# Expert rows added to the residual by accumulating DMAs in the last stage of a transformer block

### Which function is being tuned?

```python
x = layernorm(x + attention(x))            # x1
h = x + layer_norm(x, ln1) @ attn_w.T
t = layer_norm(h, ln2).reshape(-1, 128)
top_vals, top_idx = top_k(t @ gate_w.T, 2)
rw = softmax(top_vals)
out = sum over the two experts e of rw[e] * ((silu(t @ gate_proj[e].T) * (t @ up_proj[e].T)) @ down_proj[e].T)
x = layernorm(x + (h + out))
```

### What was edited?

POOL's one addition of h to x1 becomes 64 additions of 64 columns, one in each of the first 64 steps of POOL's loop over expert tiles. The table moe_rows is laid out by choice of expert, then partition, then tile, so that a chunk of two tiles (four rows of 128 in each partition) is contiguous per partition; the output has the same layout and the host puts it back in order. In the last stage there are eight such chunks. POOL issues a DMA for each chunk that adds the first expert rows into x1 in SBUF, then, as each of these has landed, one that adds the second rows. yin, its loads by SP and the additions on POOL and DVE are gone; DVE's statistics, the power, the normalization and the store work by chunk.

```diff
@@ -76,7 +76,7 @@
 
     p = np.arange(P)[:, None, None]
     t = np.arange(TOKEN_TILES)[None, :, None]
-    d = (p + P * t) * TOPK + np.arange(TOPK)[None, None, :]
+    d = (p + P * np.arange(TOPK)[None, None, :]) * TOKEN_TILES + t
     fill = Y_ROWS + np.arange(P)[:, None]
     return np.concatenate([d.reshape(P, -1), fill], axis=1).astype(np.int32)
 
@@ -88,15 +88,19 @@
 NX = 5
 NWR = 4
 NR = 4
+CB = 2
+NCH = B // CB
+NG = CB * NT
+RES = B * NT * D // 64
 
 
 def block_kernel(nc, x, par, con, dst, weights, out):
     x_v = x.rearrange("b (t p) d -> b p t d", p=P)
     w_v = weights.rearrange("p (j n) -> p j n", j=3)
-    out_v = out.rearrange("b (t p) d -> b p t d", p=P)
+    out_v = out.rearrange("p (c g) d -> c p g d", g=NG)
     expert_rows = nc.dram_tensor("expert_rows", [X_ROWS, ROW], F32, kind="Internal").ap()
     moe_rows = nc.dram_tensor("moe_rows", [Y_ROWS, D], F32, kind="Internal").ap()
-    moe_v = moe_rows.rearrange("(b t p k) d -> b p t (k d)", p=P, k=TOPK, t=NT)
+    moe_v = moe_rows.rearrange("(k p c g) d -> k c p (g d)", p=P, k=TOPK, g=NG)
 
     with ExitStack() as ctx:
         def sb(name, shape, dt=F32):
@@ -119,6 +123,8 @@
         bv_wide = sb("bv_wide", [P, P])
         bias_out = sb("bias_out", [P, NT, D])
         mhalf = sb("mhalf", [P, 2 * NT])
+        x1_flat = lambda at: x1_all[:, :, :, :].rearrange("p b t d -> p (b t d)")[:, at]
+        h_flat = lambda at: h_all[:, :, :, :].rearrange("p b t d -> p (b t d)")[:, at]
 
         xin = ring("xin", [P, NT, D], n=NX)
         xT = ring("xT", [P, S])
@@ -196,12 +202,11 @@
         idx = ring("idx", [P, 1], I32, n=RING)
         ysb = ring("ysb", [P, D], n=RING)
 
-        yin = ring("yin", [P, NT, TOPK, D], n=RING)
-        st3 = sb("st3", [P, NT, 6])
-        mv3 = ring("mv3", [P, NT, 2])
-        var3 = ring("var3", [P, NT])
-        rs3 = ring("rs3", [P, NT])
-        shift3 = ring("shift3", [P, NT])
+        st3 = ring("st3", [P, NG, 6])
+        mv3 = ring("mv3", [P, NG, 2])
+        var3 = ring("var3", [P, NG])
+        rs3 = ring("rs3", [P, NG])
+        shift3 = ring("shift3", [P, NG])
 
         banks = [ctx.enter_context(nc.psum_tensor(f"bank{i}", [P, 512], F32)) for i in range(8)]
 
...
-        xr_in, y_sent, y_in, o_sent = sems("xr_in", RING), sems("y_sent", RING), sems("y_in", RING), sems("o_sent", RING)
+        first_in, second_in = sems("first_in", NCH), sems("second_in", NCH)
@@ -324,14 +330,6 @@
                     sp.dma_start(xrow[r][:, :], expert_rows[bass.ds(at, P), :]).then_inc(xr_in[r], 16)
 
             looped_steps(sp, load_rows, MOE_TILES, 0)
-
-            for r in range(RING):
-                sp.wait_ge(y_sent[r], 16 * len(range(r, MOE_TILES, RING)))
-            for b in range(B):
-                if b >= RING:
-                    sp.wait_ge(sm["z_done"], b - RING + 1)
-                sp.dma_start(yin[b % RING][:, :, :, :].rearrange("p t k d -> p t (k d)"), moe_v[b]
-                             ).then_inc(y_in[b % RING], 16)
 
 
         @block.tensor
@@ -609,20 +607,20 @@
 
             looped_steps(act, experts, MOE_TILES, 3)
 
-            def finish(s, live):
-                if live(1):
-                    b = s - 1
-                    act.wait_ge(sm["shift3_done"], b + 1)
-                    act.wait_ge(sm["rs3_done"], b + 1)
-                    for t in range(NT):
-                        A(x1_all[:, b, t, :], x1_all[:, b, t, :], ACT.Identity,
-                          bias=shift3[b % 2][:, t:t + 1], scale=rs3[b % 2][:, t:t + 1]).then_inc(sm["o_done"], 1)
-                    act.wait_ge(sm["o_done"], NT * b + NT)
-                    act.dma_start(out_v[b], x1_all[:, b, :, :]).then_inc(o_sent[b % RING], 16)
-
-            straight_steps(finish, B, 1)
+            def finish(c):
+                act.wait_ge(sm["shift3_done"], c + 1)
+                for g in range(NG):
+                    A(x1_flat(slice((c * NG + g) * D, (c * NG + g + 1) * D)),
+                      x1_flat(slice((c * NG + g) * D, (c * NG + g + 1) * D)), ACT.Identity,
+                      bias=shift3[c % 2][:, g:g + 1], scale=rs3[c % 2][:, g:g + 1]).then_inc(sm["o_done"], 1)
+                act.wait_ge(sm["o_done"], NG * c + NG)
+                act.dma_start(out_v[c], x1_all[:, c * CB:(c + 1) * CB, :, :].rearrange("p b t d -> p (b t) d")
+                              ).then_inc(o_sent[c % RING], 16)
+
+            for c in range(NCH):
+                finish(c)
             for i in range(RING):
-                act.wait_ge(o_sent[i], 16 * (B // RING))
+                act.wait_ge(o_sent[i], 16 * (NCH // RING))
 
 
         @block.vector
@@ -867,32 +865,33 @@
 
             looped_steps(dve, experts, MOE_TILES, 3)
 
-            def finish(s, live):
-                if live(0):
-                    dve.wait_ge(sm["z0_done"], s + 1)
-                    V.tensor_tensor(x1_all[:, s, :, :], x1_all[:, s, :, :], yin[s % RING][:, :, 1, :], ALU.add
-                                    ).then_inc(sm["z_done"], 1)
-                    dve.wait_ge(sm["z_done"], s + 1)
-                    for t in range(NT):
-                        V.bn_stats(st3[:, t, :], x1_all[:, s, t, :]).then_inc(sm["st3_done"], 1)
-                    for t in range(NT):
-                        dve.wait_ge(sm["st3_done"], NT * s + t + 1)
-                        if s >= 2:
-                            dve.wait_ge(sm["shift3_done"], s - 1)
-                        V.bn_aggr(mv3[s % 2][:, t, :], st3[:, t, :]).then_inc(sm["mv3_done"], 1)
-                    dve.wait_ge(sm["mv3_done"], NT * s + NT)
-                    if s >= 2:
-                        dve.wait_ge(sm["rs3_done"], s - 1)
-                    V.tensor_scalar(var3[s % 2][:, :], mv3[s % 2][:, :, 1], EPS, None, ALU.add).then_inc(sm["var3_done"], 1)
-                if live(1):
-                    b = s - 1
-                    dve.wait_ge(sm["rs3_done"], b + 1)
-                    if b >= 2:
-                        dve.wait_ge(sm["o_done"], NT * (b - 1))
-                    V.scalar_tensor_tensor(shift3[b % 2][:, :], mv3[b % 2][:, :, 0], -1.0, rs3[b % 2][:, :],
-                                           ALU.mult, ALU.mult).then_inc(sm["shift3_done"], 1)
-
-            straight_steps(finish, B, 1)
+            def shift(c):
+                dve.wait_ge(sm["rs3_done"], c + 1)
+                if c >= 2:
+                    dve.wait_ge(sm["o_done"], NG * (c - 1))
+                V.scalar_tensor_tensor(shift3[c % 2][:, :], mv3[c % 2][:, :, 0], -1.0, rs3[c % 2][:, :],
+                                       ALU.mult, ALU.mult).then_inc(sm["shift3_done"], 1)
+
+            def finish(c):
+                if c >= 1:
+                    shift(c - 1)
+                dve.wait_ge(second_in[c], 16)
+                for g in range(NG):
+                    V.bn_stats(st3[c % 2][:, g, :], x1_flat(slice((c * NG + g) * D, (c * NG + g + 1) * D))
+                               ).then_inc(sm["st3_done"], 1)
+                for g in range(NG):
+                    dve.wait_ge(sm["st3_done"], NG * c + g + 1)
+                    if c >= 2:
+                        dve.wait_ge(sm["shift3_done"], c - 1)
+                    V.bn_aggr(mv3[c % 2][:, g, :], st3[c % 2][:, g, :]).then_inc(sm["mv3_done"], 1)
+                dve.wait_ge(sm["mv3_done"], NG * c + NG)
+                if c >= 2:
+                    dve.wait_ge(sm["rs3_done"], c - 1)
+                V.tensor_scalar(var3[c % 2][:, :], mv3[c % 2][:, :, 1], EPS, None, ALU.add).then_inc(sm["var3_done"], 1)
+
+            for c in range(NCH):
+                finish(c)
+            shift(NCH - 1)
 
 
         @block.gpsimd
@@ -942,9 +941,6 @@
 
             pool.wait_ge(sm["h_done"], B)
             pool.wait_ge(sm["x1_done"], NT * B)
-            whole = lambda a: a[:, :, :, :].rearrange("p b t d -> p (b t d)")
-            G.tensor_tensor(whole(x1_all), whole(x1_all), whole(h_all), ALU.add).then_inc(sm["res_done"], 1)
-
             last_row = pool.to_reg(Y_ROWS - 1)
 
             def experts(s, r, live):
@@ -964,25 +960,36 @@
                         out=moe_rows[:, :], out_offset=bass.IndirectOffsetOnAxis(ap=idx[r3][:, :], axis=0),
                         in_=ysb[r3][:, :], in_offset=None, bounds_check=last_row, oob_is_err=False
                     ).then_inc(y_sent[r3], 16)
+                if not isinstance(s, int) or s < 64:
+                    at = bass.ds(s * RES, RES)
+                    G.tensor_tensor(x1_flat(at), x1_flat(at), h_flat(at), ALU.add).then_inc(sm["res_done"], 1)
 
             looped_steps(pool, experts, MOE_TILES, 3)
 
-            pool.wait_ge(sm["res_done"], 1)
-
-            def finish(s, live):
-                if live(0):
-                    pool.wait_ge(y_in[s % RING], turn(s, s % RING))
-                    G.tensor_tensor(x1_all[:, s, :, :], x1_all[:, s, :, :], yin[s % RING][:, :, 0, :], ALU.add
-                                    ).then_inc(sm["z0_done"], 1)
-                if live(1):
-                    b = s - 1
```

(41 more changed lines are left out.)

### Where does the old version spend its time?

How to read it: one execution, slowest core, us unless ns; L and a number is a source line. 1 busy time by engine, 2 the same in 40 slices (tenths; PEclk the granted TensorE clock), 3 DMA queues, 4 the chain that set the end, 5 groups by cost and what they waited for, 6 DMA issues and landing times.

```text
span 403.7 us, 9351 instructions
## 1 busy us (share of the span) xinstructions
PE 309.9 (77%) x2041; PEld 268.2 (66%) x2042; DVE 287.6 (71%) x1108; ACT 189.6 (47%) x474; POOL 210.4 (52%) x276
## 2 busy tenths in 40 slices
PE   3999888888765204999999999999999999970000
PEld 2788777776544103888888898988888898860000
DVE  2589999999998725766666666666666666634992
ACT  3887757677643202444444434344443434420552
POOL 0031888788787785243434343444434444354992
PEclk9999999999975555999999999999999999995555
DMA  6610111144511131112111111111111111105871
GB/s 200 198 52 26 42 63 57 54 145 151 198 35 41 47 94 25 41 39 56 42 52 39 52 41 45 50 40 52 39 52 41 45 50 39 42 12 156 213 205 53
DMA packets 33853, 29.52 MB, mean 73 GB/s; under 512 B 4753, under 2 KB 31381, under 8 KB 33696
## 3 DMA queue, kind: packets, MB, share of 16 engines
q1 hardware_dynamic: 24576, 18.36, 16.3%
q0 software_dynamic: 4320, 8.47, 6.1%
q10 hardware_dynamic: 4928, 2.36, 2.0%
HBM read 18.02 MB, written 11.61 MB: 73 GB/s over the span
## 4 chain that ended last, share of the span: by engine, by line
PE 54%; DVE 29%; issue 7%; DMA 4%; POOL 3%; ACT 2%; SPq 0%; DVEq 0%; ACTq 0%; POOLq 0%
PE bank L503 15%; PE bank L465 8%; PE bank L467 8%; PE bank L466 8%; PE bank L493 8%; DVE y L715 2%; DVE rows L673 2%; PE bank L476 2%; DVE x_all L873 2%; POOL expert_rows L913 2%; DVE n L658 2%; DVE st L754 1%; DVE st L721 1%; DVE topi L780 1%; DVE w_lo L769 1%
## 5 line engine op out<-in xcount | busy, mean ns | idle before, releaser
L963 POOL DMA_INDIRECT moe_rows<-ysb,idx x71 | 71.3, 1005 | 35.6 <-issue 18.5
L503 PE MATMUL bank<-wd,hidT 128*128 x568 | 75.4, 276 | 0.7 <-ACT ysb L608 0.6
L913 POOL DMA_INDIRECT expert_rows<-rows,place x64 | 63.4, 990 | 17.9 <-issue 13.9
L859 DVE SCALAR_TENSOR_TENSOR hid<-sg,xrow,bank 128x512 f32<-128x512 f32 x71 | 53.1, 748 | 24.2 <-PE bank L467 22.5
L503 PEld LDWEIGHTS bank<-wd,hidT 128*128 128x128 f32 x568 | 69.0, 192 | 1.4 <-issue 1.3
L608 ACT ACTIVATE ysb<-bank 128x128 f32<-128x128 f32 x71 | 19.8, 278 | 102.6 <-PE bank L503 102.6
L465 PE MATMUL bank<-w_hi,t_hi 128*128 x142 | 62.2, 438 | 3.8 <-DVE t_lo L851 3.8
L959 POOL TENSOR_TENSOR idx<-xrow,zero_i 128x1 int32<-128x1 int32 x71 | 12.7, 180 | 86.9 <-issue 56.9
L849 DVE CAST t_hi<-t 128x128 fp32r<-128x128 f32 x71 | 19.9, 281 | 51.8 <-ACT t L595 51.8
L467 PE MATMUL bank<-w_hi,t_lo 128*128 x142 | 56.5, 398 | 0.0
L466 PE MATMUL bank<-w_lo,t_hi 128*128 x142 | 56.2, 396 | 0.0
(11 more groups left out here) (122 smaller groups left out, 592.7 us busy)
## 6 DMA issues: line engine op xcount, KB each, us to landing
xrow<-expert_rows SPq DMA_DIRECT2D x71, 65.0 KB, 1.8
w_raw<-weights SPq DMA_DIRECT2D x16, 256.0 KB, 3.9
yin<-moe_rows SPq DMA_DIRECT2D x16, 256.0 KB, 3.8
xin<-x SPq DMA_DIRECT2D x16, 128.0 KB, 2.2
wd<-weights SPq DMA_DIRECT2D x1, 2048.0 KB, 9.2
out<-x_all ACTq DMA_DIRECT2D x16, 128.0 KB, 3.3
moe_rows<-ysb,idx POOLq DMA_INDIRECT x71, 2.4
expert_rows<-rows,place POOLq DMA_INDIRECT x64, 2.3
```

Of the source, the lines that this page charges most:

```text
L503: last = mm(banks[7][:, 0:P], hidT[i2][:, c * P:(c + 1) * P], wd[:, bass.ds(w + c * P, P)], start=(c == 0), stop=(c == NC - 1))
L859: V.scalar_tensor_tensor(hid[i2][:, :], sg[i2][:, :], xrow[r1][:, D:D + 1], banks[2 + i2][:, :], ALU.mult, ALU.mult).then_inc(sm["hid_done ...
L913: G.indirect_dma_start(out=expert_rows[:, :], out_offset=bass.IndirectOffsetOnAxis(ap=place[b % NR][:, t, k:k + 1], axis=0), in_=rows[b % ...
L963: G.indirect_dma_start(out=moe_rows[:, :], out_offset=bass.IndirectOffsetOnAxis(ap=idx[r3][:, :], axis=0), in_=ysb[r3][:, :], in_offset=No ...
```

### How long did it take before?

| What | Value |
|---|---|
| Median of three runs | 406.17 us (405.88 to 406.26) |
| Profiled execution, first to last instruction | 403.7 us |
| PE busy | 309.9 us (77%) |
| VectorE (DVE) busy | 287.6 us (71%) |
| POOL busy | 210.4 us (52%) |
| ScalarE (ACT) busy | 189.6 us (47%) |
| Cast t_hi<-t on DVE (L849), mean of 71 | 281 ns |

### What happened to the run time?

Change in run time: +0.72%.

The changed kernel took 409.00 us (408.89 to 409.28) against 406.22 us before: ratio 1.0072, 95% interval 1.0053 to 1.0091. The forecast was 402.0 us. The profiled execution lasted 407.4 us against 403.7.

A forecast was written before the change was run, and what follows sets the result against it. The prediction took POOL's addition to bound the head, and POOL's issuing, then ScalarE's pace, the last stage. Head gain 3.65 us, last stage 34.1 against 33.7: net about 3.3 us, perhaps more; forecast 402.0 us, range 395.5 to 411.

The forecast's parts named there:

- the sign: Whole kernel: predicted faster, with chances 0.67 faster, 0.09 same, 0.24 slower.
- The head: Start of the middle stage: cutting POOL's addition into 64 pieces frees DVE's first cast, gaining about 3.65 us.
- the first complete chunk stands after about 12.8 us: Last stage: eight DMA issues before the first second-row one, at 1.0 us each, and 3.8 us to landing.
- the landing: Last stage: a DMA takes 3.8 us to landing, priced like the indirect DMAs.
- The pace: Last stage: 2.9 us for first statistics, power and shift, then eight chunks at ScalarE's 2.3 us each, 18.4 us.
- The sum: Last stage 34.1 us against 33.7, no gain; with 3.65 us gained at the head, net about 3.3 us.
- direct DMAs that might issue faster than indirect ones: Last stage, POOL's issuing: perhaps a little more gain than the net of about 3.3 us.
- The rival that the prediction named: Last stage: slower accumulating DMAs, 4 MB in 46 us, move the end to about 415 us; slower side's chance 0.24.

### Why was the prediction wrong?

The forecast was 402.0 us, 4.2 us less; measured were 409.0 us, 2.8 more than before. The time lies within the stated range of 395.5 to 411 us, but the sign was wrong.

**Main cause.** The last stage became 6.9 us longer in the traces, because its first chunk of two tiles can be used only 19.0 us after the last scatter was issued, where the first tile before could be used after 5.2 us. POOL issues the adds of the first expert rows of all eight chunks before the first add of second rows, and its one queue was saturated: 2.69 MB, more than ten DMAs of 256 KB, moved at some 181 GB/s before the first chunk was complete. Two runs show both halves of the cause. With only three first adds ahead, and the same DMAs, VectorE's first statistics began 9.2 us after the first issue in place of 16.2, and the kernel took 405.0 us. With copies in place of adds, which leave out the sums, and in the same order, they began after 10.7 us at 291 GB/s, and it took 403.6 us. The kernel before took 405.7 us beside these two runs, and the changed kernel would take an estimated 408.6. How far the two savings overlap is open: no run has both.

**The head: mechanism right, size nearly.** The prediction said that POOL's one addition of h held VectorE's first cast for 3.65 us, and that 64 pieces would cost nothing in the loop. In the trace before, the cast runs from 153.18 to 157.11 and POOL's addition ends at 157.01: a cast that elsewhere takes 0.23 us lasted 3.93 and ended 0.1 us after the addition. In the trace after it takes 0.23 us. The Trainium skill says in "SBUF — State Buffer", section "Who interferes with whom", that VectorE and GpSimd share a pair of ports which casts, among others, can use, and that whoever issues first holds the pair for its whole instruction while the other is blocked. The trace agrees. With the addition cut up and the last stage left as it was the kernel took 402.5 us where the kernel before took 405.7, ratio 0.992. In the changed kernel PE's first multiplication by an expert's weights began 3.69 us earlier, and the last scatter was issued 3.23 us earlier. Part of the lead went in the first tiles, in which PE worked longer at the lower clock: it began at 153.89 and the granted clock was 0.50 (1.2 GHz) to 158 us and on average 0.74 over 158 to 160, where before it had begun at 157.58 and the clock was 0.50 to 160 and on average 0.90 over 160 to 162, and 1.00 (2.4 GHz) from then on. At the third cast the lead was 3.68 us, at the fourth 2.61; why some 0.6 us of it came back later is not shown. Then POOL's first add started 2.78 us after the last scatter's issue, where SP's first load had started after 2.22, so 2.67 of the 3.65 us reached the start of the last stage.

**The step that failed: "the first complete chunk stands after about 12.8 us".** It priced the nine DMAs up to that chunk by POOL's issuing, 1.0 us each, and then one landing of 3.8 us, as that of a plain load. Measured were 16.2 us, 3.4 more. The term that failed is the landing. POOL began the ninth issue only 4.54 us after the first, and this DMA then took 11.64 us to land, not 3.8. The prediction took a landing time from loads of which at most four were in flight, and laid it on a queue that was being filled faster than it emptied: POOL issued eleven in 9.82 us, 0.89 each, and at 181 GB/s a DMA of 256 KB needs 1.45 us. That the sum missed by no more than 3.4 us is luck: the issues were priced some 4.5 us too dear and the landing 7.8 us too cheap.

**The pace.** The prediction had a first turn of 2.9 us and then ScalarE's 2.3 us a chunk, 21.3 us in all. Measured were 22.45 us, with a first turn of 2.7 us and then 2.58 us a chunk, and ScalarE did not set this pace: VectorE waited for POOL's power before it began the next chunk, so the statistics (0.87), the aggregation and variance (0.6), the power (1.03) and the shift followed each other. With the shift put after the next chunk's statistics the pace was 2.19 us, ScalarE alone needed 2.06, and the kernel took 405.3 us against an estimated 408.6.

**The end.** From the last normalization to the end of the span the changed kernel needs 6.56 us against 5.17, which the prediction did not price.

**The sum.** Forecast for the span: 403.7 less the 3.25 us of its sum, 400.45. The misses are 1.0 us at the start of the stage (2.67 gained, not 3.65), 3.4 for the first chunk, 1.15 for the pace and 1.4 at the end: 6.95, which gives the 407.4 that was profiled. The first chunk is the largest of them, and it alone cancels the gain that was forecast. The misses are read from one trace of each kernel, and traces differ by up to 1.0 us in code that was left alone, so the smaller ones are not certain. The forecast of 402.0 us lay another 0.9 us below the sum, for direct DMAs that might issue faster than indirect ones. They did, at 0.88 us against 1.01, but it gained nothing, since the queue and not POOL's issuing held the first chunk.

**The rival that the prediction named.** It was that adding DMAs move far fewer bytes per microsecond, so that 4 MB take 46 us. Adding did slow the queue, from 291 to 181 GB/s, and the time did end on the slower side. It worked in another way: at 181 GB/s the 4.2 MB of the 16 adds need some 23 us, not 46, and the time was lost by what stood ahead of the first chunk. The processing behind that wait did get shorter, 22.45 us against 30.67: with the additions gone from POOL and VectorE and two tiles in a turn it gave 8.2 us, of which no run separates the two, and the wait in front took 13.8.

### What carries over to other kernels?

Price the first item of a pipelined stage by what the queue holds ahead of it, in bytes over the rate of that kind of DMA, and not by issue time plus an unloaded landing time; then issue in the order in which the consumer can use what lands. If an engine issues DMAs and also computes for the chain, look at what its program order puts ahead of each computation: here the kernel with three first adds ahead gave back some 3.1 of the 7.0 us in that way. A change of two parts is best run by its parts: here the cut-up addition alone was 3.2 us faster and was hidden by the new last stage.

### What was not expected of the hardware?

- An adding DMA cost more in two places: 0.88 us of POOL for an issue against 0.55 for a copy of the same shape, and 181 GB/s against 291 with POOL's queue alone on the engines. The copies also moved in larger packets, 5,600 on the queue in the whole kernel against 6,624, and no run separates that from the adding. The Trainium skill says in "DMA: Bandwidth & Descriptors", section "Rules for kernel authors", that an accumulating DMA reads its destination and writes it later. The slower rate is in line with that.
- The span ended 8.44 us after POOL's last operation in the changed kernel (398.96 to 407.4), and 8.43 to 8.45 us after it in each of the three variants of it (three first adds ahead, copies, the shift moved), whether ScalarE's last normalization ended 5.46 or 6.6 us before the end. In the kernel before and in the one with the residual pieces alone it was 7.07 and 7.06 us. So in the changed kernel the end seems to follow POOL and not the last store, and the 1.4 us lost at the end seem to lie there. What POOL does in that time the trace doesn't show, and no run was made on it.
